# A graph-network cell over a gathered table: direct groups last, more load slots, adjacency further ahead, stores one step later

### What does this kernel compute?

```python
hidden = emb[items]                                   # items 2048 x 50, emb 12501 x 128
input_in  = A[:, :, :50] @ (hidden @ w_in.T  + b_in)  + b_iah
input_out = A[:, :, 50:] @ (hidden @ w_out.T + b_out) + b_oah
gi = concat([input_in, input_out], 2) @ w_ih.T + b_ih # 2048 x 50 x 384
gh = hidden @ w_hh.T + b_hh
i_r, i_i, i_n = split(gi, 3, 2)
h_r, h_i, h_n = split(gh, 3, 2)
resetgate = sigmoid(i_r + h_r)
inputgate = sigmoid(i_i + h_i)
newgate = tanh(i_n + resetgate * h_n)
return newgate + inputgate * (hidden - newgate)
```

### What does the change do?

The direct groups become five and stand behind the 49 tiles instead of between them (before at entries 13, 20, 27, 34). Embedding loads have slots of their own number, twelve for eight; the row staging has seven for eight. The adjacency has four slots of three groups for three. TensorE starts the groups before the last direct entry is through, marks the gate banks pair by pair, and takes gates 3 and 4 ahead of the aggregations 5 and 6. SyncE issues a pair's store at the next even step. The table's bias comes by SyncE's queue, the aggregation's by ScalarE's.

```diff
+STORE_LAG = 2
-ADJ_SLOTS = 3
+ADJ_SLOTS = 4
-TABLE_SLOTS = 8
+EMB_SLOTS = 12
+STAGE_SLOTS = 7
-DIRECT, DIRECT_AT, DIRECT_STEP = 4, 13, 7
+DIRECT = 5
 def direct_at(i):
-    g = directs_before(i)
-    return g if g < DIRECT and i == DIRECT_AT + g * DIRECT_STEP else None
+    return i - TABLE_TILES if i >= TABLE_TILES else None
...
             load_emb(0)
             sp.dma_start(ident[:, :], identity).then_inc(ident_loaded, 16)
-            sp.dma_start(spread[:, :, :], b_agg).then_inc(spread_loaded, 16)
+            sp.dma_start(bias_tab[:, :], b_tab.partition_broadcast(128)).then_inc(biases_loaded, 16)
...
-                if s % 2 == 1:
-                    at = (s - 1) % TAIL_SLOTS
-                    sp.wait_ge(result_ready, r * (BODY // 2) + s // 2 + 1)
-                    sp.dma_start(out[r * (BODY // 2) + s // 2],
-                                 result[:, at:at + 2, :, :].rearrange("p g q c -> p (g q c)"))\
-                        .then_inc(result_stored[s // 2 % 2], 16)
+                if s % 2 == 0 and not (is_first(r) and s < STORE_LAG):
+                    store_pair(*later(r, s, -STORE_LAG))
             over_groups(sp, step)
+            for s in range(LAST - STORE_LAG, LAST, 2):
+                store_pair(FULL_ROUNDS, s)
...
-            for i in range(1, ENTRIES):
-                if i + 1 < ENTRIES:
-                    transpose_emb(i + 1)
+            for i in range(1, ENTRIES - 1):
+                transpose_emb(i + 1)
                 for n in range(2):
                     linear(i, n)
...
-            def mark_banks():
-                pe.wait_ge(row_ready, 2 * ENTRIES)
+            def mark_pair(p):
+                pe.wait_ge(row_ready, 2 * ENTRIES - PAIRS + p + 1)
...
             def aggregate(r, s):
                 g = r * BODY + s
                 slot, adj_slot, c = s % ROW_SLOTS, (s // TRIO) % ADJ_SLOTS, s % TRIO
+                if is_first(r) and s < DIRECT:
+                    pe.wait_ge(row_ready, 2 * (TABLE_TILES + s + 1))
...
-            pe.wait_ge(row_ready, 2 * (DIRECT_AT + (DIRECT - 1) * DIRECT_STEP + 1))
             aggregate(0, 0)
+            linear(ENTRIES - 1, 0)
+            mark_pair(0)
+            linear(ENTRIES - 1, 1)
             aggregate(0, 1)
-            mark_banks()
+            mark_pair(1)
             def step(r, s):
                 ahead = later(r, s, 2)
-                if is_first(r) and s == 0:
-                    gates(r, s)
-                    aggregate(*ahead)
+                if is_first(r) and s < DIRECT:
+                    if s == 0:
+                        gates(r, s)
+                        aggregate(*ahead)
+                        mark_pair(2)
+                    elif s < DIRECT - 2:
+                        aggregate(*ahead)
+                        gates(r, s)
+                    else:
+                        gates(r, s)
+                        if s == DIRECT - 1:
+                            aggregate(r, DIRECT)
+                            aggregate(r, DIRECT + 1)
                     return
...
+            act.dma_start(spread[:, :, :], b_agg).then_inc(spread_loaded, 16)
             act.dma_start(bias_ih[:, :], b_ih.partition_broadcast(128)).then_inc(biases_loaded, 16)
-            act.dma_start(bias_tab[:, :], b_tab.partition_broadcast(128)).then_inc(biases_loaded, 16)
```

More of the change, by code:

```diff
@@ L43 @@
 assert BODY % ROW_SLOTS == 0 and BODY % (X_SLOTS * AGG_BANKS) == 0 and BODY % (TRIO * ADJ_SLOTS) == 0
-assert DIRECT + TABLE_SLOTS <= ROW_SLOTS
+assert DIRECT + STAGE_SLOTS <= ROW_SLOTS and ENTRIES % (2 * PAIRS) == 0
 assert BODY % TAIL_SLOTS == 0 and GROUPS % 2 == 0 and LAST % 2 == 0 and ROW_SLOTS % 2 == 0
@@ L69, in later @@
     return r + (s + n) // BODY, (s + n) % BODY
-def directs_before(i):
-    return min(DIRECT, max(0, -(-(i - DIRECT_AT) // DIRECT_STEP)))
 def direct_at(i):
-    g = directs_before(i)
-    return g if g < DIRECT and i == DIRECT_AT + g * DIRECT_STEP else None
[L81 to L86, removed]
+    return i - TABLE_TILES if i >= TABLE_TILES else None
 def exists(r, s):
@@ L130, in build @@
         ident = sbuf("ident", [128, 128])
-        emb_rows = sbuf("emb_rows", [128, TABLE_SLOTS, 2, HIDDEN])
+        emb_rows = sbuf("emb_rows", [128, EMB_SLOTS, 2, HIDDEN])
         emb_high = sbuf("emb_high", [HIDDEN, 2, TABLE_TILE], f32r)
@@ L158, in build @@
         w_low_ready = sem("w_low_ready")
-        banks_marked = sem("banks_marked")
+        pairs_marked = sem("pairs_marked")
         zeroed = sem("zeroed")
-        emb_loaded = [sem(f"emb_loaded{s}") for s in range(TABLE_SLOTS)]
+        emb_loaded = [sem(f"emb_loaded{s}") for s in range(EMB_SLOTS)]
         ident_loaded = sem("ident_loaded")
@@ L170, in build @@
         row_ready = sem("row_ready")
-        row_stored = [sem(f"row_stored{s}") for s in range(TABLE_SLOTS)]
+        row_stored = [sem(f"row_stored{s}") for s in range(STAGE_SLOTS)]
         lane_ready = sem("lane_ready")
@@ L209, in load_emb @@
             def load_emb(t):
-                s, r = t % TABLE_SLOTS, t // TABLE_SLOTS
+                s, r = t % EMB_SLOTS, t // EMB_SLOTS
                 if r > 0:
-                    sp.wait_ge(state_copied, t - TABLE_SLOTS + 1)
-                    sp.wait_ge(emb_transposed, entry_of(t - TABLE_SLOTS) + 1)
+                    sp.wait_ge(state_copied, t - EMB_SLOTS + 1)
+                    sp.wait_ge(emb_transposed, t - EMB_SLOTS + 1)
                 sp.dma_start(emb_rows[:, s, :, :], emb_v[t]).then_inc(emb_loaded[s], 16)
@@ L227, in load_adj, with store_pair @@
                         load_block(r, s, half, b)
+            def store_pair(r, s):
+                pair, at = r * (BODY // 2) + s // 2, s % TAIL_SLOTS
+                sp.wait_ge(result_ready, pair + 1)
+                sp.dma_start(out[pair], result[:, at:at + 2, :, :].rearrange("p g q c -> p (g q c)"))\
+                    .then_inc(result_stored[s // 2 % 2], 16)
             load_emb(0)
             sp.dma_start(ident[:, :], identity).then_inc(ident_loaded, 16)
-            sp.dma_start(spread[:, :, :], b_agg).then_inc(spread_loaded, 16)
+            sp.dma_start(bias_tab[:, :], b_tab.partition_broadcast(128)).then_inc(biases_loaded, 16)
             for t in range(1, TABLE_TILES):
@@ L279, in _ @@
                     ).then_inc(rows_loaded[g], 16)
-            for s in range(TABLE_SLOTS):
-                pool.wait_ge(row_stored[s], 16 * len(range(s, TABLE_TILES, TABLE_SLOTS)))
+            for s in range(STAGE_SLOTS):
+                pool.wait_ge(row_stored[s], 16 * len(range(s, TABLE_TILES, STAGE_SLOTS)))
             def step(r, s):
@@ L315, in transpose_emb @@
             def transpose_emb(i):
-                g, t = direct_at(i), tile_at(i)
+                g = direct_at(i)
                 if g is None:
-                    pe.wait_ge(emb_loaded[t % TABLE_SLOTS], 16 * (t // TABLE_SLOTS + 1))
+                    pe.wait_ge(emb_loaded[i % EMB_SLOTS], 16 * (i // EMB_SLOTS + 1))
                 else:
@@ L324, in transpose_emb @@
                 for n in range(2):
-                    source = emb_rows[:, t % TABLE_SLOTS, n, :] if g is None else rows[:, g, n, H_AT:ROW]
+                    source = emb_rows[:, i % EMB_SLOTS, n, :] if g is None else rows[:, g, n, H_AT:ROW]
                     last = nc.tensor.transpose(agg_ps[:, at + n * 128:at + (n + 1) * 128], source, ident[:, :])
@@ L357, in _ @@
             linear(0, 1)
-            for i in range(1, ENTRIES):
-                if i + 1 < ENTRIES:
-                    transpose_emb(i + 1)
+            for i in range(1, ENTRIES - 1):
+                transpose_emb(i + 1)
                 for n in range(2):
                     linear(i, n)
-            def mark_banks():
-                pe.wait_ge(row_ready, 2 * ENTRIES)
[L367 to L373, removed]
+            def mark_pair(p):
+                pe.wait_ge(row_ready, 2 * ENTRIES - PAIRS + p + 1)
+                if p == 0:
+                    pe.wait_ge(w_high_ready, 2)
+                    pe.wait_ge(w_low_ready, 2)
+                for q in range(2):
+                    last = nc.tensor.matmul(gate_ps[p][:, q * BANK:q * BANK + GATES * HIDDEN], w_high[:, 0, 0:128],
+                                            w_high[:, 0, :], start=True, stop=True)
+                last.then_inc(pairs_marked, 1)
             def aggregate(r, s):
@@ L440, in store_rows @@
             def store_rows(t):
-                s = t % TABLE_SLOTS
-                act.wait_ge(row_ready, 2 * (entry_of(t) + 1))
+                s = t % STAGE_SLOTS
+                act.wait_ge(row_ready, 2 * (t + 1))
                 act.wait_ge(state_copied, t + 1)
@@ L453, in _ @@
                 if direct_at(i) is None:
[L454 to L467, removed]
+                    if i >= STAGE_SLOTS:
+                        act.wait_ge(row_stored[i % STAGE_SLOTS], 16 * (i // STAGE_SLOTS))
+                    nc.scalar.activation(rows[:, DIRECT + i % STAGE_SLOTS, :, H_AT:ROW],
```

(22 more changed lines are left out.)

### Where does the old version spend its time?

One profiled execution on the slowest core, in us unless ns is written; L12 is line 12 of the kernel. 1 busy time (PEld: TensorE's weight loads), 2 busy tenths in 40 slices (PEclk: granted clock), 3 DMA queues, 4 the chain that ended last, 5 costly groups with the idle time before them and its releaser, 6 DMA issues.

```text
span 1416.0 us, 29688 instructions
## 1 busy us (share of the span) xinstructions
PE 1395.9 (99%) x8968; PEld 1392.1 (98%) x8968; DVE 1121.5 (79%) x2014; ACT 1008.6 (71%) x2157; POOL 845.5 (60%) x863
## 2 busy tenths in 40 slices
PE   8998999999999999999999999999999999999998
PEld 8998999999999999999999999999999999999998
DVE  7995877877877877877877877877877877877877
ACT  3333777777777777777777777777777777777776
POOL 4002776666666666666666666666666666666660
PEclk9999999999999999999999999999999999999999
DMA  9998999999999999999999999999999999999993
GB/s 336 413 407 324 349 372 346 334 340 338 332 338 335 337 328 333 336 333 337 338 337 339 331 338 326 337 339 329 337 337 334 336 329 332 342 332 330 339 341 108
DMA packets 166951, 473.62 MB, mean 334 GB/s; under 512 B 31232, under 2 KB 81984, under 8 KB 166912
## 3 DMA queue, kind: packets, MB, share of 16 engines
q0 software_dynamic: 65296, 320.31, 65.9%
q1 hardware_dynamic: 93856, 113.04, 24.7%
q10 hardware_dynamic: 7760, 39.78, 6.9%
HBM read 380.73 MB, written 92.27 MB: 334 GB/s over the span
## 4 chain that ended last, share of the span: by engine, by line
PE 96%; DMA 2%; DVE 1%; issue 0%; SPq 0%; ACT 0%; ACTq 0%; POOL 0%; DVEq 0%; POOLq 0%
PE gate_ps L405 60%; PE agg_ps L388 29%; PE gate_ps L339 5%; DMA emb_rows<-emb 1%; PE agg_ps L326 1%; DMA table<-rows 1%; DMA bias_tab<-b_tab 0%; DMA rows<-table,near_index 0%; DVE rows L549 0%; DVE diff L616 0%; DVE result L622 0%; SPq L220 0%; DVE clamped L581 0%; SPq L214 0%; DVE new L597 0%
## 5 line engine op out<-in xcount | busy, mean ns | idle before, releaser
L297 POOL DMA_INDIRECT rows<-table,near_index x812 | 823.6, 1014 | 501.0 <-issue 215.6
L405 PE MATMUL gate_ps<-w_high,x_high 128*125 128x384 f32 x1640 | 594.1, 362 | 1.1 <-ACT gate_ps L480 1.1
L405 PE MATMUL gate_ps<-w_high,x_low 128*125 128x384 f32 x1640 | 555.1, 338 | 0.0
L405 PE MATMUL gate_ps<-w_low,x_high 128*125 128x384 f32 x1640 | 551.5, 336 | 0.0
L388 PE MATMUL agg_ps<-adj,rows 125*128 125x150 f32 x3280 | 486.7, 291 | 5.3 <-DMA rows<-table,near_index 5.3
L388 PEld LDWEIGHTS agg_ps<-adj,rows 125*128 125x128 f32 x3280 | 464.4, 189 | 5.7 <-DMA rows<-table,near_index 5.6
L472 ACT ACTIVATE x_high<-agg_ps 128x500 fp32r<-128x500 f32 x410 | 243.9, 595 | 171.7 <-PE agg_ps L388 169.2
L490 ACT ACTIVATE rz<-gate_ps 125x512 f32<-125x512 f32 x410 | 244.7, 597 | 146.0 <-PE gate_ps L405 144.8
L597 DVE TENSOR_TENSOR new<-rz,rows 125x256 f32<-125x256 f32 x410 | 174.9, 427 | 193.0 <-ACT rz L490 183.0
L589 DVE TENSOR_TENSOR x_low<-agg_ps,x_high 128x500 fp32r<-128x500 f32 x410 | 279.1, 681 | 52.4 <-ACT x_high L472 11.9
L405 PEld LDWEIGHTS gate_ps<-w_high,x_high 128*125 128x125 f32 x1640 | 305.3, 186 | 1.4 <-DVE x_low L589 1.4
(11 more groups left out here) (41 smaller groups left out, 441.1 us busy)
## 6 DMA issues: line engine op xcount, KB each, us to landing
out<-result SPq DMA_DIRECT2D x205, 256.0 KB
adj<-adjacency SPq DMA_DIRECT2D x548, 75.0 KB
table<-rows ACTq DMA_DIRECT2D x49, 768.0 KB, 7.5
rows<-table,near_index POOLq DMA_INDIRECT x812, 6.5
adj<-adjacency SPq DMA_DIRECT2D x274, 37.5 KB
emb_rows<-emb SPq DMA_DIRECT2D x49, 128.0 KB, 7.4
item<-items POOLq DMA_DIRECT2D x1, 432.0 KB, 6.1
w_all<-w_ih ACTq DMA_DIRECT2D x1, 384.0 KB, 4.6
```

The lines of the kernel that those rows point to most:

```text
L297: pool.indirect_dma_start(out=rows[:, slot, q, :], out_offset=None, in_=table, in_offset=bass.IndirectOffsetOnAxis(ap=near_index[:, part, ...
L405: last = nc.tensor.matmul(pair[0:HALF, q * BANK:q * BANK + GATES * HIDDEN], x[:, x_slot, 2 * n + q, 0:HALF], w[:, n, :], start=False, stop ...
```

### How long did it take before?

| | |
|---|---|
| time, median of 3 runs | 1420.07 us (1417.96 to 1420.12) |
| the profiled execution | 1417.8 us, span 1416.0 us |
| TensorE busy | 1395.9 us, 99% |
| VectorE, ScalarE, GpSimd busy | 79%, 71%, 60% |
| DMA | 334 GB/s mean, 473.62 MB |
| table store, embedding load, issue to landing | 7.5 us, 7.4 us (medians) |

### Did it help?

The kernel needs nearly the same time, 0.46% more.

The changed kernel takes 1425.94 us (1424.62 to 1426.31, six runs) against 1419.39 us before, measured beside it: a ratio of 1.0046, interval 1.0035 to 1.0056. It is slower by about 6.5 us. The execution profiled took 1426.31 us.

What follows compares the result with a forecast made beforehand. TensorE was taken to bound the kernel at 3.12 us per group; seam 5.0 us less, table stage nearly even, bias load perhaps half a microsecond less: 1415.3 us, range 1410.5 to 1419.5.

Steps and rivals of the forecast that it cites:

- First wrong step: Loop over the groups: TensorE never waits at 3.12 us per group, so later stores and further adjacency are worth nothing.
- Second wrong step: Table stage: 2 to 4 us of new waits against 2 to 3 us of old load waits that go, nearly even.
- the further adjacency: Loop: an adjacency fetched further ahead should be worth nothing, since TensorE never waits there.
- the twelve load slots: Table stage: with the first tiles and seven store slots, should absorb most of up to 10 us over 49 tiles.
- the start: Start of the kernel: the bias load issued sooner may give half a microsecond.
- the seam: Passage from table stage to loop: 7.0 us removed, a fifth direct entry adds 1.99 us, net 5.0 us less.
- The gather's wait of 5.28 us: Seam before: TensorE runs dry because group 4's gather needs the last table tile stored; forecast to go.
- the slow products behind it: Seam before, at lower clock: aggregation 2.37 us against 1.02, gates 2.45 against 2.10; 1.35 + 0.35 us forecast to go.
- The stated way to the other side: Table stage: store queue fills early, seven slots make later tiles pay for DMA; 7 us longer, 1422 us; slower 0.07.

### Why was the prediction wrong?

The forecast was 1415.3 us, 4 us faster than before; measured were 1425.9, 6.5 us slower.

**The main cause is the fourth adjacency slot.** With three slots, and all else as changed, the kernel takes 1417.0 us: 9 us less than the changed kernel, and a little less than the one before (0.9987 of it, interval 0.9978 to 0.9997). Of these 9 us, 4.9 lie in the loop over the groups and 4.2 in the table stage. The fourth slot alone, put into the kernel before, costs 6 to 7 us (median 1425.05 against 1418.84 beside it, ratio 1.0048, interval 1.0032 to 1.0065).

**First wrong step: that nothing in the diff touches the work of the loop.** The prediction took 3.12 us a group from the profile and let the adjacency go further ahead for nothing, since TensorE waits for nothing there. TensorE does still wait for nothing, and yet a group takes 3.136 us where it took 3.124; over 400 groups that is 4.9 us. The instructions are the same and so is the clock (1.00), but the addresses differ: a slot is 7200 bytes a partition (2 x 3 x 300 numbers of 4 bytes), and a fourth one moves every tile allocated after it. Three runs show that addresses, and not the count of slots or the distance ahead, do it. With unused bytes in place of the fourth slot, so that only the later tiles move, the groups take 3.138 us and the kernel 1424.9 us. With each slot padded by 224 bytes, three slots and four run alike at 3.151 us a group, 1430.8 and 1430.3 us. And with three slots the changed kernel has the pattern of the kernel before, to the nanosecond, although its adjacency and the tiles behind lie 4096 bytes further on because of the twelve embedding slots.

In the profile it looks like this: the same twelve products of a group's gates take 2.09 us in one group and 2.14 in the next, and which is which repeats exactly with the slots. Kernels with the same pattern have the adjacency and the tiles behind it at places that differ by nothing or by whole multiples of 256 bytes (4096 in the one pair, 7424 behind the padded slots); the moves that changed the pattern are not such multiples (7200 leaves 32, three paddings of 224 leave 160). No run was made to try that 256. Which of the moved tiles TensorE feels was not tried either; of those behind the adjacency it reads the two halves of the split sums, as the weights of the gates. Why a move changes the pace is open. The Trainium skill, SBUF — State Buffer, in the section on Door 1, the DMA port swizzle, says that SBUF has lines of 16 bytes and that an access that crosses into a new one pays. All the moves here are whole multiples of 16 bytes (7200, 4096 and 224), so by that rule the pace would have stayed; the runs show 3.124, 3.136, 3.138 and 3.151 us.

**Second wrong step: that the table stage comes out nearly even.** The prediction saw that tiles without direct entries between them ask for more than the DMA engines carry. It put 2 to 4 us of new waits against 2 to 3 us of old ones that would go, and the further adjacency at nothing. The stage grew by 6.5 us, from 111.7 to 118.2, 0.2 of it the transposes of an entry more. Of the 6.5 us, 4.2 go with the fourth slot: with three the stage takes 114.0 us, 2.3 more than before, not far above the forecast. The rows of SyncE's queue suggest why: it issues an adjacency block with each tile as long as slots are to be filled, the two together took it 2.66 us, and TensorE wants a tile each 1.99. With four slots TensorE's weight loads wait 17 times for a tile, 8.9 us in all; with three, never.

Behind all of this stand full DMA engines. The direct groups moved to the end in the kernel before, with eight slots for loads and for rows and three for the adjacency, lengthen the stage by 6.8 us, and the windows show DMA shares of 1.03 at 399 to 414 GB/s while TensorE waits 8.2 us for tiles. The last table store lands at 127.9 us in the kernel before and also with the direct groups last, at 128.2 in the changed kernel with three slots and at 129.9 in the changed kernel: in none of them is the table ready sooner. The Trainium skill, DMA: Bandwidth & Descriptors, in the section on where 436 GB/s comes from, puts the ceiling of the sixteen ports at 435 GB/s; the trace of the kernel before stays just under it, with 423 GB/s in its fullest ten us. How much of the 6.8 us the twelve load slots take back, which the prediction counted on, was not tried by itself: the changed kernel with three slots also begins its first product 2.7 us later than that one, and its loads run ahead meanwhile.

**Third, a small one: the start.** Half a microsecond was to be won by the bias load; the first product of the table stage starts 2.5 us later, at 9.8 us. TensorE waits 2.4 us for the aggregation's bias where it waited 0.8, and begins the sum of the biases 1.5 us later. The other 1.0 us is slower work behind the wait: a product takes 0.47 us where it takes 0.31 before. With the two bias loads back in their old queues the products take 0.47 us too, and there the granted clock is 0.50 (1.2 GHz) from 8 to 11 us. The wait is still 2.4 us in that run, so the order of the loads is not the cause. Twelve embedding loads at the start instead of eight, which share the DMA engines with the bias, are the likely one; that was not tried.

**Right: the seam.** The gather's wait of 5.28 us and the slow products behind it are gone, and the seam, with the products of a fifth direct entry in it, is 5.5 us shorter; 5.0 were forecast. But by itself that is no gain: with the direct groups last in the kernel before, the seam gives 5.8 us and the table stage takes 6.8, and the kernel takes 1419.5 us, ratio 1.0006 (0.9996 to 1.0015). The wait was not removed but moved to where the DMA engines are the limit.

The stated way to the other side, rows held back by seven row slots for eight, a stage 7 us longer and 1422 us, was half right. ScalarE does wait for stores to free one of the seven slots, 16.7 us in the changed kernel and 37.2 us in it with three adjacency slots, and never in the two kernels with eight. But with eight slots the stage grew as well, with the waits at the loads; and 4.2 us of the growth are the adjacency's.

### What carries over to other kernels?

A stage that keeps the DMA engines full is priced by its bytes: filler work taken out from between its tiles comes back as waits, at the loads or at the stores as the slots have it. Compare when its last store lands: where that has not moved, the stage has not become faster, however its waits have shifted. A change of a buffer's size moves all tiles allocated behind it, so a loop that has no waits can still change its pace; compare the time of one instruction group between the two traces, to the nanosecond, before blaming the order of the work. To take such a buffer out of suspicion, put in unused bytes of its size and time that.

### What did the runs show of the hardware that was not expected?

The pace of TensorE's products depended on where tiles lie in SBUF, by 0.4% to 0.9% of a group with no wait in sight: 3124, 3136, 3138 and 3151 ns for the same instructions. The pattern of fast and slow groups is exact, 1 ns from round to round, and repeats with the slots that are read: every 9 groups with three slots of three groups, every 12 with four, every 3 where all slots lie whole multiples of 256 bytes apart. The aggregation that reads the slots takes 1.02 us in each case; it is the gates behind it that change.
